# Splitting the expert down products into fp32r halves on ScalarE and VectorE in a fused attention and mixture-of-experts kernel

### What does this kernel compute?

```python
x = layernorm(x + attention(x, w_qkv, w_proj, b_proj))
xf = x.reshape(-1, 128)
shared_out = silu(xf @ sw1) * (xf @ sw3) @ sw2
s = sigmoid(xf @ router_w.T)                 # the two best experts of s + bias
comb = ...                                   # gates, [tokens, 8], zero but for two
h = gelu(einsum('nd,edh->neh', xf, ew1))     # ups of the experts
y = einsum('neh,ehd->ned', h, ew2)           # downs of the experts
routed_out = einsum('ned,ne->nd', y, comb)
x = layernorm(x + shared_out + routed_out)
```

### What was edited?

- Some downs are made of three fp32r matmuls instead of one fp32 product: those of experts 1, 4 and 7 in chunks 0 to 6, and of experts 0, 1, 3, 4, 6 and 7 in chunks 7 to 15, 75 of the 128 in all. ScalarE copies the scaled `act_h` to `h_hi` in fp32r, VectorE subtracts it from `act_h` to give `h_lo`. The halves of `e2` are made once, by VectorE, in the last part of attention.
- `act_h` gets 6 places in place of 4, and the halves of h have 4 each; ScalarE waits for a place by its last reader.
- The last norm moves from VectorE to ScalarE, as scale times x plus a shift; GpSimd makes the shift, -mean times rstd, in a further instruction behind the power.
- The downs follow the ups by seven steps in place of six, so the transpose of the last sum comes one up later too.
- VectorE adds x after the second pair of the shared expert, not after the first. `sig`, `silu` and `gated` lie in other places of the on-chip memory.

```diff
+H_RING = 6
+PART_RING = 4
...
+        e2_hi, e2_lo = (parts[:, 1, i].rearrange("p (e c) -> p e c", c=C) for i in range(2))
...
-            dve.tensor_scalar(mean, mean, 0.5, None, ALU.mult)
+            dve.tensor_scalar(mean, mean, -0.5 if which else 0.5, None, ALU.mult)
...
+                        if last and w == STAGES:
+                            dve.tensor_copy(e2_hi, e2[:]).then_inc(e2_split, 1)
+                            dve.wait_ge(e2_split, 1)
+                            dve.tensor_tensor(e2_lo, e2[:], e2_hi, ALU.subtract).then_inc(e2_split, 1)
...
-            LAG = 6
+            LAG = 7
...
+            def in_parts(u):
+
+                return (1, 4, 7) if u <= GATES_AT[-1] else (0, 1, 3, 4, 6, 7)
...
+                def last_power(n):
+
+                    pool.wait_ge(var_in[1], n + 1)
+                    wait(pool, normed, n)
+                    pool.tensor_tensor(rstd_2[:, 1], ve_2[:, 1], neg_half[:], ALU.pow).then_inc(rstd_made, 1)
+                    pool.wait_ge(rstd_made, n + 1)
+                    pool.tensor_tensor(shifted[:], mean_2[:, 1], rstd_2[:, 1], ALU.mult).then_inc(std_out[1], 1)
...
+                    elif n - 1 in in_parts(u):
+                        i = part_number(u, n - 1)
+                        pe.wait_ge(e2_split, 2)
+                        pe.wait_ge(h_lo_out, i + 1)
+                        for k, (w, h) in enumerate(((e2_hi, h_hi), (e2_hi, h_lo), (e2_lo, h_hi))):
+                            mm = pe.matmul(y, w[:, n - 1], h[:, i % PART_RING], start=False,
+                                           stop=(n == E and k == 2))
                     else:
                         pe.wait_ge(scaled, E * u + n)
-                        mm = pe.matmul(y, e2[:, n - 1], act_h[:, (n - 1) % 4], start=False, stop=(n == E))
+                        mm = pe.matmul(y, e2[:, n - 1], act_h[:, (E * u + n - 1) % H_RING], start=False, stop=(n == E))
                     mm.then_inc(down, 1)
...
+                def make_hi(u, e):
+
+                    i = part_number(u, e)
+                    act.wait_ge(scaled, E * u + e + 1)
+                    if i >= PART_RING:
+                        act.wait_ge(down, down_of(i - PART_RING))
+                    act.activation(h_hi[:, i % PART_RING], act_h[:, (E * u + e) % H_RING],
+                                   ACT.Copy).then_inc(h_hi_out, 1)
+
+                def last_norm(u):
+
+                    v = u % 2
+                    act.wait_ge(std_out[1], u + 1)
+                    wait(act, stored[v], 16 * (u // 2))
+                    for t in range(CT):
+                        ins = act.activation(o_t[:, v, t], banks(OUT_BANK)[:, t], ACT.Identity,
+                                             bias=shifted[:, t:t + 1], scale=rstd_2[:, 1, t:t + 1])
+                    ins.then_inc(normed, 1)
...
+                        if u and s == 0 and E - 1 in in_parts(u - 1):
+                            make_hi(u - 1, E - 1)
...
+                        if e and e - 1 in in_parts(u):
+                            make_hi(u, e - 1)
+                        if u and e == 3:
+                            last_norm(u - 1)
...
+                make_hi(CHUNKS - 1, E - 1)
+                last_norm(CHUNKS - 1)
...
-                def last_norm(u):
...
+                def make_lo(u, e):
+
+                    if e not in in_parts(u):
+                        return
+                    i = part_number(u, e)
+                    dve.wait_ge(h_hi_out, i + 1)
+                    dve.tensor_tensor(h_lo[:, i % PART_RING], act_h[:, (E * u + e) % H_RING],
+                                      h_hi[:, i % PART_RING], ALU.subtract).then_inc(h_lo_out, 1)
...
                         for e in range(UPS - LAG, E):
                             scale(u - 1, e)
+                            make_lo(u - 1, e - 1)
...
+                        if u and s == 0:
+                            make_lo(u - 1, E - 1)
...
-                        if u and s == 0:
+                        if u and s == 1:
                             add_x1(u - 1)
...
                     for e in range(UPS - LAG):
                         scale(u, e)
+                        if e:
+                            make_lo(u, e - 1)
                         if u and e == 1:
                             last_statistics(u - 1)
...
-                        if u and e == 3:
-                            last_norm(u - 1)
...
+                    make_lo(CHUNKS - 1, e - 1)
+                make_lo(CHUNKS - 1, E - 1)
                 add_x1(CHUNKS - 1)
                 last_statistics(CHUNKS - 1)
-                last_norm(CHUNKS - 1)
```

More of the change, by code:

```diff
@@ L167, in seq_postln_moe_kernel @@
         w_split = sem("w_split")
+        e2_split = sem("e2_split")
         x_biased = sem("x_biased")
@@ L978, in seq_postln_moe_kernel @@
         with ExitStack() as ctx:
[L979 to L982, removed]
+            sig, silu, gated = (qk_all[:, WIDE + i, 0].rearrange("p (s n) -> p s n", n=NC) for i in range(3))
+            act_h = sb("act_h", [P, H_RING, NC], ctx=ctx)
+            h_hi = sb("h_hi", [P, PART_RING, NC], F32R, ctx=ctx)
+            h_lo = sb("h_lo", [P, PART_RING, NC], F32R, ctx=ctx)
+            shifted = sb("shifted", [P, CT], ctx=ctx)
+            h_hi_out = sem("h_hi_out", ctx)
+            h_lo_out = sem("h_lo_out", ctx)
+            rstd_made = sem("rstd_made", ctx)
             u2T = sb("u2T", [C, NC], ctx=ctx)
@@ L1009, in banks, with part_number, down_of @@
                 return psum[:, i].rearrange("p (t c) -> p t c", t=CT)
+            def in_parts(u):
+                return (1, 4, 7) if u <= GATES_AT[-1] else (0, 1, 3, 4, 6, 7)
+            def part_number(u, e):
+                return sum(len(in_parts(v)) for v in range(u)) + in_parts(u).index(e)
+            def down_of(i):
+                return next(DOWNS * u + e + 2 for u in range(CHUNKS) for e in in_parts(u) if part_number(u, e) == i)
             @block.sync
@@ L1043, in _ @@
                     if n:
-                        power(pool, n - 1, 1)
+                        last_power(n - 1)
                     if 0 < n < CHUNKS - 1:
                         split_lo(n + 1)
-                power(pool, CHUNKS - 1, 1)
+                last_power(CHUNKS - 1)
             @block.tensor
@@ L1125, in split_hi, with place_free @@
                     act.activation(xh[:, n % 2], x1T(n), ACT.Copy).then_inc(x_hi_out, 1)
+                def place_free(u, e):
+                    item = E * u + e - H_RING
+                    if item >= 0:
+                        v, o = divmod(item, E)
+                        if o in in_parts(v):
+                            act.wait_ge(h_lo_out, part_number(v, o) + 1)
+                        else:
+                            act.wait_ge(down, DOWNS * v + o + 2)
+                def make_hi(u, e):
[13 more added lines that the diff above has]
+                    ins.then_inc(normed, 1)
                 for u in range(CHUNKS):
@@ L1137, in _ @@
                         act.wait_ge(up, UPS * u + 2 * SB + e + 1)
-                        user = e - 4 if e >= 4 else e - 4 - 1
-                        wait(act, down, DOWNS * u + user + 2)
-                        act.activation(act_h[:, e % 4], psum[:, H_BANKS[(2 * SB + e) % 4]],
+                        place_free(u, e)
+                        act.activation(act_h[:, (E * u + e) % H_RING], psum[:, H_BANKS[(2 * SB + e) % 4]],
                                        ACT.Gelu).then_inc(gelu_out, 1)
+                        if e and e - 1 in in_parts(u):
+                            make_hi(u, e - 1)
+                        if u and e == 3:
+                            last_norm(u - 1)
                     if u + 1 in GATES_AT[1:]:
@@ L1166, in scale @@
                         dve.wait_ge(comb_in[u % CH], 16 * (u // 2 + 1) if u % CH == 0 else 32 * (u // 2 + 1))
-                    dve.tensor_tensor(act_h[:, e % 4], act_h[:, e % 4], comb_of(u, e), ALU.mult).then_inc(scaled, 1)
-                def last_norm(u):
[L1171 to L1177, removed]
+                    h = act_h[:, (E * u + e) % H_RING]
+                    dve.tensor_tensor(h, h, comb_of(u, e), ALU.mult).then_inc(scaled, 1)
+                def make_lo(u, e):
[5 more added lines that the diff above has]
+                                      h_hi[:, i % PART_RING], ALU.subtract).then_inc(h_lo_out, 1)
                 def last_statistics(u):
                     dve.wait_ge(sum_tr, u + 1)
+                    wait(dve, normed, u)
                     statistics(dve, chain, 1, banks(OUT_BANK))
```

### What did one profiled run look like?

The page is one execution under the profiler, slowest core; times in us unless marked ns, Lnnn a source line. Parts: engine busy times, 40 slices in busy tenths (PEclk is TensorE's granted clock), DMA queues, the critical chain, the costliest instruction groups (busy, mean ns, idle before and its releaser), DMA issues. The chain is left out here.

```text
span 1294.3 us, 19984 instructions
## 1 busy us (share of the span) xinstructions
PE 1242.8 (96%) x7964; PEld 487.4 (38%) x7964; DVE 470.7 (36%) x1306; ACT 1065.1 (82%) x935; POOL 97.0 (7%) x108
## 2 busy tenths in 40 slices
PE   8789999999999999999999999999998999999997
PEld 5422223323323332233223322332333656666664
DVE  4302003222221432232132323222232687767765
ACT  5589999999999999999999999999997343433332
POOL 1000000000001000000010000000000111111111
PEclk9979999999999999999999999999999999999999
DMA  6615102210402131040123103112201233333330
GB/s 229 193 34 164 53 29 82 82 38 30 135 30 67 50 115 38 29 136 29 46 71 115 38 29 117 48 38 95 66 10 52 87 139 147 116 134 125 147 138 25
DMA packets 48385, 108.25 MB, mean 84 GB/s; under 512 B 7456, under 2 KB 26784, under 8 KB 46240
## 3 DMA queue, kind: packets, MB, share of 16 engines
q1 hardware_dynamic: 47136, 102.72, 23.7%
q10 hardware_dynamic: 1152, 4.19, 1.0%
HBM read 73.08 MB, written 33.82 MB: 83 GB/s over the span
## 5 line engine op out<-in xcount | busy, mean ns | idle before, releaser
L917 ACT ACTIVATE p_sb<-psum 128x1536 f32<-128x1536 f32 (+1 forms) x683 | 919.6, 1624 | 10.9 <-PE psum L824 10.9
L841 PE MATMUL psum<-p_sb,v_w 128*32 128x512 f32 x4096 | 548.1, 607 | 0.1
L824 PE MATMUL psum<-q_sb,k_sb 32*128 32x512 f32 x2048 | 345.3, 498 | 30.7 <-ACT p_sb L917 23.5
L824 PEld LDWEIGHTS psum<-q_sb,k_sb 32*128 32x128 f32 x2048 | 128.9, 182 | 500.0 <-ACT p_sb L917 484.2
L1059 PE MATMUL psum<-parts,w_hi 128*128 128x512 f32 x384 | 179.7, 549 | 2.0 <-PEq L710 2.0
L1141 ACT ACTIVATE act_h<-psum 128x512 f32<-128x512 f32 x128 | 76.5, 597 | 122.0 <-PE psum L1059 120.3
L946 DVE COPY o_sb<-psum 128x512 f32<-128x512 f32 x64 | 44.3, 692 | 362.4 <-PE psum L841 362.4
L1081 PE MATMUL psum<-act_h,e 128*128 128x512 f32 x256 | 130.9, 594 | 1.0 <-DVE act_h L1167 0.8
L841 PEld LDWEIGHTS psum<-p_sb,v_w 128*32 128x32 f32 x4096 | 80.7, 108 | 127.4 <-issue 126.4
L1059 PEld LDWEIGHTS psum<-parts,w_hi 128*128 128x128 f32 x384 | 71.9, 191 | 72.8 <-issue 66.8
L949 DVE RECIPROCAL r_sb<-psum 128x16 f32<-128x16 f32 x64 | 16.5, 258 | 219.5 <-PE psum L849 219.5
(11 more groups left out here) (101 smaller groups left out, 707.5 us busy)
## 6 DMA issues: line engine op xcount, KB each, us to landing
q_sb<-q_rows SPq DMA_DIRECT2D x32, 512.0 KB, 3.4
qk_all<-comb_rows SPq DMA_DIRECT2D x8, 2048.0 KB, 6.9
q_rows<-parts SPq DMA_DIRECT2D x24, 512.0 KB, 5.1
k_rows<-parts SPq DMA_DIRECT2D x24, 512.0 KB, 5.1
k_sb<-k_rows SPq DMA_DIRECT2D x128, 96.0 KB
q_sb<-comb_rows SPq DMA_DIRECT2D x8, 1024.0 KB, 4.3
k_sb<-comb_rows SPq DMA_DIRECT2D x8, 1024.0 KB, 6.6
x_sb<-in_xT ACTq DMA_DIRECT2D x8, 512.0 KB, 5.8
```

The costliest lines, as they stand in the source:

```text
L824: mm = pe.matmul(psum[:, i % (2 * TRIPLE)], k_sb[rows, u, t * P:(t + 1) * P].bitcast(F32R), q_sb[rows, u, c * NC:(c + 1) * NC].bitcast(F32 ...
L841: mm = pe.matmul(psum[32 * j:32 * j + 32, 6 + o % 2], v_w[:, u, t, j, :], p_sb[:, (first_unit + j) % P_RING, :], start=(t == 0), stop=(t = ...
L917: act.activation(p_sb[:, at:at + len(units), :], psum[:, bank:bank + len(units), :], ACT.Exp).then_inc(exps, 1)
```

### How fast was the old version?

| | |
|---|---|
| time, median of 3 runs | 1295.36 us (1294.71 to 1296.05) |
| time of the profiled execution | 1295.96 us |
| its span in the profile | 1294.3 us |
| PE busy over the span | 1242.8 us (96%) |
| ACT busy over the span | 1065.1 us (82%) |
| DVE busy over the span | 470.7 us (36%) |
| POOL busy over the span | 97.0 us (7%) |

### What did the forecast say?

TensorE was taken to bound the feed-forward stage: -11.3 us from 75 shorter downs, +1 for stalls and +1 at the end give -9.3 us, so 1286.0 us, range 1282.5 to 1292.5.

### What happened to the run time?

The kernel now needs 0.92% more time.

The changed kernel took 1307.93 us (median of 5 runs, 1304.1 to 1309.57), the kernel before 1295.36 us (5 runs). The ratio is 1.0092, with a 95% interval of 1.0073 to 1.0111: about 12 us slower, where about 9 us faster was forecast.

The account below looks back on a forecast made before the run.

Parts of the forecast that it names:

- TensorE sets the pace, and a down of three fp32r matmuls is about 0.15 us shorter than one in fp32: Feed-forward stage: TensorE is busy throughout, so shorter downs shorten it; 75 downs save 11.3 us in all.
- VectorE comes to 14.8 us and ScalarE to 11.5 in a chunk, so both fit: Late chunks: with halves added and the norm moved, both engines' work stays within the 16.5 us period.
- Stalls of 1 us over the whole stage: Feed-forward stage: 1 us allowed for in-order waits, such as ScalarE's norm waiting for GpSimd and holding back Gelus.
- The other side that the prediction named: Nine six-half chunks: VectorE or its ScalarE round trip limits, period 17.8 us, about 1299 us; chance of slower 0.07.
- The end, +1 us: Kernel end: GpSimd's second instruction (up to 1.0 us) and the last expert's copy and subtract add about 1 us.

### Why was the prediction wrong?

The forecast was 9 us faster (1286 us); the kernel became about 12 us slower, 1307.9 us against 1295.4. The main cause is the place of the last norm on ScalarE. With nothing changed but that norm moved from behind the Gelu of expert 3 to behind that of expert 6, the kernel took 1287.1 us, a ratio of 0.9929 (0.9905 to 0.9953) to the kernel before, where the change as made has 1.0092 (1.0073 to 1.0111).

Point by point:

- **TensorE sets the pace, and a down of three fp32r matmuls is about 0.15 us shorter than one in fp32: right.** With the norm moved, TensorE is busy for all of a late chunk's 16.42 us, against 17.43 before: 1.01 us for six downs, 0.17 each. From the first of the three fp32r matmuls to the next up it is 0.69 us, where the fp32 down costs 0.85. The Trainium skill, "FP8 and Floating Point Precision", TensorE Precision Notes, gives true fp32 four passes through the array. If each fp32r matmul is one such pass, three of them would save a quarter of 0.85 us, an estimate of 0.21 us a down; the trace goes the same way with somewhat less, 0.17.
- **VectorE comes to 14.8 us and ScalarE to 11.5 in a chunk, so both fit: right as sums** (14.53 us, and 10.57 where 11.5 was forecast), and of no help. With the norm moved nearly the same busy times (14.45 and 10.58) go with no wait of TensorE in a late chunk. A sum of busy time says that the work fits, and not that it comes in time.
- **Stalls of 1 us over the whole stage: the step that failed.** The prediction named the mechanism (the norm waits for GpSimd and holds back the Gelus) but put no duration on it. In a late chunk of the changed kernel ScalarE ends the Gelu of expert 3 at 1214.0 us, waits 2.83 us for the shift, norms for 1.4 us, and starts the Gelu of expert 4 at 1218.20, though its up was done at about 1215.4. That delay of 2.7 us goes through the queue of each engine: VectorE waits 2.1 us for this Gelu, then scales and subtracts, and TensorE waits for a low half of h, for the low half of the next x (whose high half ScalarE also makes behind the norm), and for another half. The late period is 18.07 us against 16.42 with the norm moved, 1.65 us in each of eight, 13.2 us in all. In the three intervals in which VectorE makes gates the moved norm gives back 2.7, 0.8 and 1.1 us. Together that is about 18 us for the place of the norm, where 1 us was allowed.
- **The other side that the prediction named: near in number, not in cause.** It had VectorE or the round trip between VectorE and ScalarE as the limit in the nine chunks with six halves, with waits of 1.3 us in each and 1299 us in all. The late period did grow past that (18.07 us against 17.8), but neither engine was full, and with the norm moved the same round trip held TensorE nowhere in those chunks.
- **Wait and work together, not the wait alone.** With the wait kept at the old place and the norm's work moved, the kernel took 1291.5 us, with a late period of 16.67 us: the same idle 2.82 us cost 0.25 us a chunk. Wait and work together cost 1.65. What counts is how late the next Gelu (expert 4) starts. Behind the transposes of the chunk it starts 3.76 us with the norm moved, when its up is done, 5.10 us with the wait alone and 6.49 us with both: delays of 1.34 and 2.73 us, which lengthen the period by 0.25 and 1.65. So the first 1.1 us or so are taken up between the engines (by the PSUM banks and the places for h, as I read it; an estimate from these two delays), and the rest goes into the period one for one. Without any down in halves even both did no harm: 1295.1 us and 17.44 us a chunk, though that Gelu started 5.67 us behind the transposes, where the kernel before has 3.75. The halves hang a down on two more steps in those queues; that this is what makes the delay harmful is argued and was not separated from their load and from the shorter period.
- **VectorE's part in the chunks with gates: left out of the sum.** In the changed kernel TensorE waits 2.38 us in one of them for a subtract that stands behind the last part of the gates; the lag of seven puts only five scalings ahead of that part, and two of its small instructions took 1.26 and 1.15 us beside GpSimd's work, where they take 0.16 and 0.19 otherwise. With the norm moved, 1.22 us of that wait are left, and the interval takes 19.76 us against 18.44 before. A wait can also bring the clock down: after one of 1.43 us in the changed kernel the starts of the matmuls stood 0.43 us apart for some 3.5 us, at 1.2 GHz, and the granted clock over that interval was 0.92.

```profile
1054.42 0.64 PE L1116 MATMUL psum<-h_hi,parts 128*128 128x512 f32 x1 [1.43 <-DVE h_lo L1251]
1054.86 0.63 PE L1116 MATMUL psum<-h_lo,parts 128*128 128x512 f32 x1
...
1076.08 0.47 PE L1116 MATMUL psum<-h_hi,parts 128*128 128x512 f32 x1 [2.38 <-DVE h_lo L1251]
1076.38 0.39 PE L1116 MATMUL psum<-h_lo,parts 128*128 128x512 f32 x1
```

- **The end, +1 us: too much.** From the last transposes to the end it grew by 0.4 us (7.75 to 8.14): GpSimd's shift took 0.20 us and not 1.0. The last chunk, though, took 14.19 us against 14.17 although six of its downs are shorter; with the norm moved it took 13.03, so the same waits ate their gain.

The sum with measured terms, for the eight late periods: 8 x (-1.01 + 1.65) = +5.1 us; in the three intervals with gates +5.6 us; in the other three between the first and the seventh transposes -1.0 us; up to the first +1.9 us, and 0.4 us at the end: +12.0 us, the difference of the spans (1306.3 - 1294.3). Of the +1.9 us, 1.7 come from the first up, which starts at 999.5 us against 997.8; over the seven profiled kernels that start lies from 994.6 to 999.5 us, so it is not laid to the change. From there to the first transposes it is 24.3 us against 24.1, with one up more ahead of them (0.7 us, the lag of seven) and three shorter downs. Both kernels run their first ups in part at the lower clock (granted 0.50 from 1000 to 1003 us in the changed kernel, 0.71 from 996 to 1000 us before); of the seven only the one with the norm moved did not, and had 22.8 us there, so some 1.5 of the 21.3 us between these two spans (1306.3 and 1285.0) come from this, and not from the norm's place.

### What carries over to other kernels?

When work moves to an engine that feeds the bottleneck through an in-order queue, work out how much later the next urgent instruction of that queue will start at the new place (wait plus the work put in front, less the time it would have waited for its own input anyway), and hold it against what the buffers between the engines take up; here a delay of 1.3 us was nearly free and one of 2.7 us cost 1.65 us a chunk. Put an instruction with a late input behind the work that is ready and urgent: moving four activations three experts later, with no work saved, took the kernel from 1307.9 to 1287.1 us. And a step of the sum that is named as a risk gets a duration from the rows, which were there (1.0 to 1.4 us for the power, 1.37 for the norm), instead of a round allowance.

### What did the runs show of the hardware?

- VectorE can shut GpSimd out for long. GpSimd's subtract of 128x512 took 1.27 us where it started in a gap of VectorE's work, and 4.75 us where it started inside an unbroken run of VectorE instructions with two SBUF inputs. With that subtract moved to VectorE (0.68 us there) the kernel went from 1324.9 to 1305.2 us, although VectorE had more to do. It works the other way too: in the changed kernel a scaling of usually 0.69 us took 1.47 beside GpSimd's subtract, and a VectorE instruction of 128x4 that takes 0.16 us otherwise took 1.26.

  The Trainium skill, "SBUF — State Buffer", Who interferes with whom, says that a VectorE instruction with two SBUF inputs contends with a GpSimd one that reads SBUF, that the lock on the ports which they share is exclusive, and that the order of issue decides who blocks. The trace agrees that the two contend. If the lock were handed over at the end of each instruction, GpSimd would have waited for one of VectorE's (0.7 us); the trace shows 3.5 us more than its usual time, while six of VectorE's ran, and then a seventh that itself took 1.58 us.

```profile
1220.37 1.47 DVE L1243 TENSOR_TENSOR act_h<-act_h,k_sb 128x512 f32<-128x512 f32 x1 [0.23 <-ACT act_h L1210]
```

- Some waits of TensorE, in a stream that is full otherwise, were followed by some 3.5 us at the lower clock level, and others of the same length were not. The clock fell behind one of 1.43 us in the changed kernel and behind each one of 2.32 us with the norm on VectorE; it stayed at 1.00 behind those of 1.44 and 2.38 us in the changed kernel, behind one of 2.31 us with the norm's wait kept and its work moved, and behind the waits of 0.3 to 0.5 us in the late chunks. So the length of the wait alone does not decide it.
